# Gathered edge rows split into float32r pieces, and one-hot rows in 16 bits, in a graph layer with attention and experts

## The diff under test

Before, the float32 rows were the weights of the selection matmul, and the selection carried the edge weight. Now ScalarE multiplies each gathered row with its edge weight and writes it rounded to float32r (`high`), VectorE computes the product again and subtracts `high` (`low`), and both are multiplied with a 0/1 selection in float32r, which one VectorE operation makes for a whole group. For the adjacency, the pair's weight is split into three bfloat16 pieces in the starting stage, stored to memory with the two keys, and loaded per tile; VectorE doubles each field into pairs of equal neighbours, makes the one-hot rows in bfloat16 and multiplies the key's row with each of the three pieces; TensorE adds the three products. The build stage holds two buffers of `high` and `low`, the reload stage one. The gather waits move from TensorE to ScalarE, ScalarE's moves are spread between its splits, the next indices are written after the split rather than after the sum, and a whole further group is gathered. To make room, sources are 16-bit, destinations bfloat16, the attention's input tile has one buffer instead of two, and the last convolution's second weight is loaded in its norm stage.

```diff
+            for k in range(RUNS):
+                full = fields_psum[:, k % 2, 2 * P:3 * P].rearrange("p (b q) -> p b q", q=PB)
+                left = rest[:, k % 2, :].rearrange("p (b q) -> p b q", q=PB)
+                high_ew, mid_ew, low_ew = (of_run(k)[:, :, 2 + piece, :] for piece in range(3))
+                dve.wait_ge(high_out, k + 1)
+                nc.vector.tensor_tensor(left, full, high_ew, ALU.subtract).then_inc(rest_out, 1)
+                dve.wait_ge(rest_out, 2 * k + 1)
+                nc.vector.tensor_copy(mid_ew, left).then_inc(rest_out, 1)
+                dve.wait_ge(rest_out, 2 * k + 2)
+                nc.vector.tensor_tensor(low_ew, left, mid_ew, ALU.subtract).then_inc(fields_out, 1)
...
+            by_tile = fields[:, :, :, :].rearrange("p b f q -> p (b f q)")
+            sp.wait_ge(fields_out, RUNS)
+            sp.dma_start(d.fields[:, 0:(T + 1) * TILE_FIELDS], by_tile).then_inc(fields_stored, 16)
+            sp.dma_start(d.fields[:, (T + 1) * TILE_FIELDS:], by_tile[:, 0:TILE_FIELDS]).then_inc(fields_stored, 16)
+            sp.wait_ge(fields_stored, 32)
...
-                n = min(P, PAIRS + AHEAD * PB - k * P)
-                turned_fields = fields_psum[:, k % 2, 0:3 * P].rearrange("p (f e) -> p f e", f=3)
-                act.activation(m.keys[:, :, k * P:k * P + n], turned_fields[:, 0:2, 0:n], ACT.Copy)
-                act.activation(m.pair_ew[:, k * P:k * P + n], turned_fields[:, 2, 0:n], ACT.Copy).then_inc(fields_out, 1)
+                turned_fields = fields_psum[:, k % 2, 0:3 * P].rearrange("p (f b q) -> p b f q", f=3, q=PB)
+                act.activation(of_run(k)[:, :, 0:3, :], turned_fields, ACT.Copy).then_inc(high_out, 1)
...
+        HIGHS = 2 if building else 1
+        high, low = (sb(name, [P, HIGHS, GC, C], F32R) for name in ("high", "low"))
+        sel = sb("sel", [P, 2, GC, W], F32R)
...
+            def split_high(g, j):
+
+                s = j % SLOTS
+                act.wait_ge(gathered[s], (g - s) * (16 * GC // SLOTS) + 16 * GC)
+                act.wait_ge(summed, g + 1)
+                for c in range(GC):
+                    nc.scalar.activation(high[:, j % HIGHS, c, :], rows[:, s, c, :], ACT.Copy, scale=m.ew[:, bass.ds(g * GC + c, 1)])\
+                        .then_inc(high_ready, 1)
...
+                split_high(0, 0)
                 with act.Fori(0, T) as t:
-                    for i in range(BATCHES):
-                        move(t, i)
-                    copy_out(t)
+                    for j in range(G):
+                        if j == G - 1:
+                            copy_out(t)
+                        split_high(t * G + (j + 1), j + 1)
+                        for i in BUILD_AT.get(j, ()):
+                            move(t, i)
...
-                pe.wait_ge(gathered[s], (g - s) * (16 * GC // SLOTS) + 16 * GC)
                 pe.wait_ge(sel_ready, g + 1)
                 pe.wait_ge(added, g + SLOTS - 1)
+                pe.wait_ge(low_ready, g + 1)
                 for b in range(CB):
                     for c in range(GC):
-                        last = nc.tensor.matmul(part[s % 2][:, b, :], rows[:, s, c, b * P:(b + 1) * P], sel[:, s % 2, c, :],
-                                                start=c == 0, stop=c == GC - 1)
+                        for piece, source in enumerate((high, low)):
+                            last = nc.tensor.matmul(part[s % 2][:, b, :], source[:, j % HIGHS, c, b * P:(b + 1) * P], sel[:, s % 2, c, :],
+                                                    start=c == 0 and piece == 0, stop=c == GC - 1 and piece == 1)
...
-                pe.wait_ge(k.hot_ready, t * BATCHES + (i + 1))
+                pe.wait_ge(k.hot_ready, t * BATCHES + (i + 2))
                 pe.wait_ge(k.moved, t * BATCHES + (i + 1))
                 for q in range(PB):
                     at = q % (PB // 2) * KEYS
-                    last = nc.tensor.matmul(k.made[:, i % 2, q // (PB // 2), at:at + KEYS], k.low_hot[:, i % AHEAD, q, :],
-                                            k.key_hot[:, i % AHEAD, q, :], start=True, stop=True)
+                    for piece in range(3):
+                        last = nc.tensor.matmul(k.made[:, i % 2, q // (PB // 2), at:at + KEYS], k.low_hot[:, i % AHEAD, q, :],
+                                                k.key_hot[:, i % AHEAD, piece, q, :], start=piece == 0, stop=piece == 2)
...
             def select(g, s):
 
+                nc.vector.tensor_tensor(sel[:, s % 2, :, :], m.steps[:, 0:W].unsqueeze(1).to_broadcast([P, GC, W]),
+                                        m.dst[:, bass.ds(g * GC, GC)].unsqueeze(2).to_broadcast([P, GC, W]), ALU.is_equal).then_inc(sel_ready, 1)
+
+            def split_low(g, j):
+
+                s = j % SLOTS
+                dve.wait_ge(summed, g + 1)
                 for c in range(GC):
-                    at = bass.ds(g * GC + c, 1)
-                    last = nc.vector.tensor_scalar(sel[:, s % 2, c, :], m.iota[:, 0:W], m.dst[:, at], m.ew[:, at],
-                                                   ALU.is_equal, ALU.mult)
-                last.then_inc(sel_ready, 1)
+                    dve.wait_ge(high_ready, g * GC + (c + 1))
+                    last = nc.vector.scalar_tensor_tensor(low[:, j % HIGHS, c, :], rows[:, s, c, :], m.ew[:, bass.ds(g * GC + c, 1)],
+                                                          high[:, j % HIGHS, c, :].bitcast(F32), ALU.mult, ALU.subtract)
+                last.then_inc(low_ready, 1)
+                index(g + SLOTS, s)
 
             def add(g, j):
                 base = dve.value_load(m.base[0:1, bass.ds(g, 1)], min_val=0, max_val=N - 1)
-                dve.wait_ge(summed, g + 1)
+                dve.wait_ge(summed, g + HIGHS + 1)
                 dve.wait_ge(added, g + SLOTS)
                 to = m.agg[:, :, bass.ds(base, W)]
                 nc.vector.tensor_tensor(to, part[j % 2][:, :, :], to, ALU.add).then_inc(added, 1)
-                index(g + SLOTS, j % SLOTS)
+
+            def dup(t):
+
+                dve.wait_ge(k.fields_loaded, t * 16 + 16)
+                dve.wait_ge(k.hot_ready, t * BATCHES + 1)
+                nc.vector.tensor_copy(k.twice[:, :, :], k.fields[:, :].unsqueeze(2).to_broadcast([P, TILE_FIELDS, 2])).then_inc(k.duped, 1)
 
             def hot(t, i):
 
-                s = i % AHEAD
-                pairs = bass.ds(t * PT + i * PB, PB)
+                s, b = i % AHEAD, i % BATCHES
                 dve.wait_ge(k.built, t * BATCHES + (i + 1))
 
-                def field(f, width):
-                    part = m.pair_ew[:, pairs] if f == 2 else m.keys[:, f:f + 1, pairs].squeeze(1)
-                    return part.unsqueeze(2).to_broadcast([P, PB, width])
+                def field(f, n, width):
+                    part = k.twice[:, (b * FIELDS + f) * PB:(b * FIELDS + f + n) * PB, :]
+                    return part.unsqueeze(2).to_broadcast([P, n * PB, width // 2, 2])
 
                 def steps(width):
-                    return m.iota[:, 0:width].unsqueeze(1).to_broadcast([P, PB, width])
-                keys = k.key_hot[:, s, :, :]
-                nc.vector.tensor_tensor(keys, field(1, KEYS), steps(KEYS), ALU.is_equal).then_inc(k.hit, 1)
-                nc.vector.tensor_tensor(k.low_hot[:, s, :, :], field(0, P), steps(P), ALU.is_equal).then_inc(k.hit, 1)
+                    return m.steps[:, 0:width].rearrange("p (k e) -> p k e", e=2).unsqueeze(1).to_broadcast([P, PB, width // 2, 2])
+
+                def halves(v):
+                    return v.rearrange("p q (k e) -> p q k e", e=2)
+                hits = k.key_hit[:, :, :]
+                dve.wait_ge(k.duped, t + (1 if i < BATCHES else 2))
+                nc.vector.tensor_tensor(halves(k.low_hot[:, s, :, :]), field(0, 1, P), steps(P), ALU.is_equal).then_inc(k.hit, 1)
+                dve.wait_ge(k.hot_ready, t * BATCHES + (i + 1))
+                nc.vector.tensor_tensor(halves(hits), field(1, 1, KEYS), steps(KEYS), ALU.is_equal).then_inc(k.hit, 1)
                 dve.wait_ge(k.hit, t * (2 * BATCHES) + (2 * i + 2))
-                nc.vector.tensor_tensor(keys, keys, field(2, KEYS), ALU.mult).then_inc(k.hot_ready, 1)
+                for piece in range(3):
+                    last = nc.vector.tensor_tensor(halves(k.key_hot[:, s, piece, :, :]), halves(hits), field(2 + piece, 1, KEYS), ALU.mult)
+                last.then_inc(k.hot_ready, 1)
...
+                split_low(0, 0)
+                dup(0)
                 for i in range(AHEAD):
                     hot(0, i)
                 with dve.Fori(0, T) as t:
                     for j in range(G):
                         select(t * G + (j + 1), (j + 1) % SLOTS)
+                        split_low(t * G + (j + 1), j + 1)
+                        if j == DUP_AT:
+                            dup(t + 1)
                         for i in HOT_AT.get(j, ()):
                             hot(t, i)
                         add(t * G + j, j)
...
```

(96 more changed lines are left out.)

39 lines of the change are left out of this document (20 added, 19 removed).

## What the kernel has to compute

```python
def _inst_norm(t):                       # per head, over 64 columns
    mu, var = mean(t), var(t)
    return (t - mu) / sqrt(var + EPS)

def _hconv(x, src, dst, ew, w1, b1, w2, b2, g, b):
    h = relu(x @ w1 + b1)                                  # (6250, 256)
    msg = ew[:, None] * h[src]                             # 206250 edges, dst sorted
    agg = segment_sum(msg, dst, num_segments=6250)
    return relu(_bn(agg @ w2 + b2, g, b))

xn = layernorm(x)
h = relu(_bn(_hconv(xn, ...c1)))
h = _bn(_hconv(h, ...c2))
gnn = relu(h + xn)
mix = mixer(xn)          # k, v = inst_norm; out = q @ (k^T v) / n @ w_out + b_out
x = x + gnn + mix
x = x + experts(layernorm(x))      # top 2 of 8 experts, gelu, hidden 1024
```

## Baseline

| what | value |
|---|---|
| time, median of 3 runs | 4005.59 us (3998.91 to 4011.25) |
| profiled execution: its own time, its span | 4008.28 us, 4006.7 us |
| TensorE (PE) busy | 3454.7 us, 86% |
| VectorE (DVE) busy | 2178.0 us, 54% |
| ScalarE (ACT) busy | 800.5 us, 20% |
| GpSimd (POOL) busy | 2056.0 us, 51% |
| mean granted TensorE clock | 0.932 |
| from 400 to 1000 us (build): PE, DVE, ACT, POOL busy | 600.0, 408.6, 81.3, 448.3 us |
| from 2000 to 2500 us (reload): PE, DVE, ACT, POOL busy | 490.6, 165.6, 54.2, 330.2 us |

### Its profile

How to read it: one execution, slowest core, us unless ns; L and a number is a source line. 1 busy time by engine, 2 the same in 40 slices (tenths; PEclk the granted TensorE clock), 3 DMA queues, 4 the chain that set the end, 5 groups by cost and what they waited for, 6 DMA issues and landing times. The chain is left out here.

```text
span 4006.7 us, 70707 instructions
## 1 busy us (share of the span) xinstructions
PE 3454.7 (86%) x22183; PEld 3236.4 (81%) x22184; DVE 2178.0 (54%) x5241; ACT 800.5 (20%) x1466; POOL 2056.0 (51%) x1904
## 2 busy tenths in 40 slices
PE   0789999999999996799999999999847388989990
PEld 0589999999999993589889989888536388989990
DVE  5776666666666664533333333333266466566665
ACT  0211111111111114310111001011154233323330
POOL 1167777777777750366666666666104412021144
PEclk9889999999999997899999999999867599989995
DMA  4444444444444433544555444454224321121136
GB/s 118 154 139 147 146 143 145 143 144 146 142 144 144 147 120 136 205 159 158 174 177 165 161 159 160 159 178 141 99 83 165 131 74 60 60 78 60 39 106 197
DMA packets 234277, 541.39 MB, mean 135 GB/s; under 512 B 45721, under 2 KB 132664, under 8 KB 230624
## 3 DMA queue, kind: packets, MB, share of 16 engines
q0 software_dynamic: 92416, 254.60, 21.4%
q1 hardware_dynamic: 137693, 281.47, 19.7%
q10 hardware_dynamic: 4072, 4.40, 0.4%
HBM read 384.73 MB, written 155.56 MB: 135 GB/s over the span
## 5 line engine op out<-in xcount | busy, mean ns | idle before, releaser
L630 POOL DMA_INDIRECT sb_build_rows<-h,sb_build_idx x800 | 949.0, 1186 | 344.2 <-issue 197.1
L630 POOL DMA_INDIRECT sb_reload_rows<-h,sb_reload_idx x800 | 768.8, 961 | 537.0 <-DVE sb_reload_idx L815 319.3
L723 PE MATMUL ps_reload_out<-sb_h,sb_reload_adj 128*128 128x256 f32 x2450 | 596.8, 396 | 0.0
L723 PEld LDWEIGHTS ps_reload_out<-sb_h,sb_reload_adj 128*128 128x128 f32 x2450 | 562.4, 304 | 21.8 <-issue 11.7
L723 PE MATMUL ps_build_out<-sb_h,sb_build_adj 128*128 128x256 f32 x2450 | 572.7, 390 | 0.0
L723 PEld LDWEIGHTS ps_build_out<-sb_h,sb_build_adj 128*128 128x128 f32 x2450 | 548.4, 304 | 0.0
L699 PEld LDWEIGHTS ps_reload_part<-sb_reload_sel,sb_reload_rows 128*128 128x128 f32 x3200 | 386.7, 193 | 32.8 <-issue 29.2
L699 PEld LDWEIGHTS ps_build_part<-sb_build_sel,sb_build_rows 128*128 128x128 f32 x3200 | 383.1, 193 | 29.7 <-issue 27.1
L699 PE MATMUL ps_build_part<-sb_build_sel,sb_build_rows 128*128 128x64 f32 x3200 | 382.7, 273 | 26.9 <-DMA sb_build_rows<-h,sb_build_idx 26.9
L699 PE MATMUL ps_reload_part<-sb_reload_sel,sb_reload_rows 128*128 128x64 f32 x3200 | 384.2, 274 | 22.6 <-DVE sb_reload_sel L821 20.8
L709 PE MATMUL ps_build_made<-sb_build_key_hot,sb_build_low_hot 128*128 128x98 f32 x3200 | 376.3, 277 | 0.0
(11 more groups left out here) (314 smaller groups left out, 5156.3 us busy)
## 6 DMA issues: line engine op xcount, KB each, us to landing
adj<-sb_build_adj SPq DMA_DIRECT2D x200, 392.0 KB
sb_reload_adj<-adj SPq DMA_DIRECT2D x25, 3136.0 KB, 11.5
sb_raw<-W POOLq DMA_DIRECT2D x14, 1024.0 KB, 7.2
sb_ex_x<-routed SPq DMA_DIRECT2D x54, 256.0 KB, 2.7
expert_out<-sb_ex_y SPq DMA_DIRECT2D x52, 256.0 KB, 2.2
sb_build_rows<-h,sb_build_idx POOLq DMA_INDIRECT x800, 3.3
sb_reload_rows<-h,sb_reload_idx POOLq DMA_INDIRECT x800, 2.8
h<-sb_h SPq DMA_DIRECT2D x98, 128.0 KB, 1.7
```

The costliest lines, as they stand in the source:

```text
L630: pool.indirect_dma_start(rows[:, s, c, :], None, d.h[:, :], bass.IndirectOffsetOnAxis(ap=idx[:, s, c:c + 1], axis=0)).then_inc(gathered[s ...
L723: last = nc.tensor.matmul(out, blocks(s)[:, :, i], m.h[:, i, :], start=i == 0, stop=i == NT - 1)
```

## Measured

The edit cost 4.5% of the run time.

The kernel after takes 4186.62 us (median, 4185.8 to 4191.36) against 4007.78 us: the ratio is 1.0452, 95% interval 1.0433 to 1.0472. It is slower by 179 us; the forecast was 3930 us.

What follows compares the result with a forecast made beforehand. TensorE was taken to set the pace in both aggregation stages. Build -100, reload -55, storing and start +20 gave about -135 us at most, cut to -75 because half the float32r gain was doubtful: 3930 us, range 3780 to 4070.

Steps and rivals of the forecast that it cites:

- VectorE fits: Build stage: VectorE loses 8 us of selections, gains 11 us of splitting per tile; one-hot set 3.2 to 2.5 us.
- The float32r gain: Selection matmuls, both aggregation stages: a 64-column float32r record takes 0.09 us, saving about 95 us in each stage.
- The adjacency's term: Build stage, TensorE: three bfloat16 records replace two float32 ones per pair, 290 us against 376, 85 us less.
- 100 us of gain: Build stage: gain allowed, since gathers hold GpSimd 949 us plus about 200 us of issuing.
- The single buffer of the reload stage: Reload stage: refilling one buffer, 2.3 us against 3.3 of application, is uncovered at a tile's end; some 40 us lost.
- The rival named for "slower": 16-bit VectorE operations run at the old rate, VectorE needs 55 us per tile, about 4130 us; slower had chance 0.28.
- Field storing and the longer start: Starting stage and storing of the adjacency fields: claimed to add 20 us.

## Review

### Why the prediction was wrong

The change was forecast to save 75 us (3930 us) and cost 179 us. The main cause is the split of the gathered rows: with the 16-bit adjacency alone, selections as before, the kernel took 3899.2 us, so the splits, with the order that they brought, cost 287 us. They made TensorE wait for VectorE, and behind these waits it ran at the lower clock. Runs with parts left out or moved divide the loss:

| part | build stage | reload stage |
|---|---|---|
| after | 1393.5 us | 1248.6 us |
| ScalarE splits before it copies the dense sum out | 1307.4 | 1248.7 |
| and VectorE makes no low part | 1203.5 | 1195.5 |
| no splits at all (16-bit adjacency alone) | 1206.2 | 1147.9 |

So an order on ScalarE costs 86 us of the build stage, and VectorE's subtraction, its work and TensorE's wait for it together, taken out behind that order, 104 us there and 53 us in the reload stage. The subtraction was not taken out alone. The last 48 us of the reload stage stay with ScalarE's half, the single buffer, the float32r matmuls and the moved index writes together; no run takes these apart.

- **"VectorE fits" was the step that failed.** The forecast compared VectorE's sum per tile (8 us of selections less, 11 us of splits more) with TensorE's 51 us, and put waits of TensorE in the build stage at nothing. The sum was too low: the splits took 13.4 us per tile (0.42 us each against the 0.34 assumed), the new selections 3.3 us (eight of 0.41 us) where none were counted, and VectorE was busy 40.3 us of a tile after 34.7 before. The 0.34 us does not follow from its rows either: 1215 ns for 1024 and 975 ns for 784 elements give 0.30 to 0.32 us by their rate, and 0.45 us by the line through both. But even so VectorE was busy only 442 of 600 us. What the sum did not hold is order. VectorE makes splits, selections, one-hot rows, sums and gather indices in one program. ScalarE copied a dense sum, waiting for the tile's last application of the adjacency, ahead of the next split; VectorE stood 8.85 us behind it, and the backlog met the stretch of the next tile where splits and one-hot sets are thickest. TensorE then waited nearly four times per tile, 43 us of 600 in all. Letting ScalarE split before it copies took the time from 4186.6 to 4100.0 us; leaving out the subtraction as well took it to 3980.3 us.

- **The float32r gain was mis-sized.** A 64-column record was taken at 0.09 us, 95 us per stage. It started every 0.11 us, and sixteen took 1.78 us against 1.76 us in float32. The Trainium skill, page "TensorE: Matmul & The Clock Gate", section on weight-path perf modes, says that the fast weight load is on when there are 128 weights and their type is not FP32. Taken by its words that would include float32r; the trace agrees for bfloat16, 47 against 118 ns a record (376.3 us over 3200 before), and not for float32r.

- **The adjacency's term held.** Three bfloat16 records at 0.06 us for two float32 ones were to save 85 us of TensorE; at the 47 ns measured they save about 150 us. The build stage was allowed 100 us of gain before the gathers bind, and that held: alone, the change took it from 1293.2 to 1206.2 us, with GpSimd occupied in 597.6 of 600 us. The reload stage gained 36 us in that kernel, which the forecast did not have. TensorE's twelve waits for its selections there, 20.8 us before, were gone; which of the smaller changes did that was not isolated.

- **The single buffer of the reload stage was right, its price too low.** A wait at the tile's end was forecast, worth 40 us. It is there, 1.41 us in each tile, 35 us in all. What was missed is that TensorE comes out of it at the lower clock: the key and value projection that follows it took 5.50 us against 3.49 us in the mean of the tiles behind the first, 48 us over 24 of them. With no low part to wait for the wait was 0.70 us and the projection 4.43 us.

- **The clock was not in the forecast at all.** In the 600 us of the build stage the records show none at 1.2 GHz before and 116 us after, in 29 stretches that each began 0.1 to 2.7 us behind the end of a wait of TensorE. With ScalarE's order changed and no low part, 14 us were left, and TensorE's busy time for the same records fell from 50.6 to 45.9 us per tile: 4.7 of the 7.7 us saved, the other 3.0 us being the waits themselves. So more than half of what the splits cost a build tile was lost at the lower level, and it went when the waits went. Filling the waits with matmuls that nobody reads cut the 116 us to 61 us but saved only 28 us of 4186.6; the fillers and what idle time was left took 1.9 us more of a tile than the waits had.

- **The rival named for "slower" did not happen.** It was that 16-bit rows would run at the old rate, for 4130 us. A pass of 1024 went from 1215 to 682 ns, so it is luck that its time lies nearer to the 4186.6 us measured than the forecast. The Trainium skill, page "VectorE: DVE Perf Modes", section on what auto-detection checks, says that the doubled mode is taken if every tensor is 16-bit with a step of one; the trace agrees. Field storing and the longer start, put at 20 us, took 14.6 us.

A second buffer for the reload stage was not tried.

### What to carry to other kernels

When work moves to an engine that runs several roles in one program, draw its order over one tile: an average load of 74% did not show that VectorE stood 8.85 us behind another engine and then had 20 us without a pause. Count what a wait costs behind it, too: here TensorE lost more in slower matmuls behind its waits than in the waits. Take a pair of changes apart before judging it: here one half alone made the kernel 2.7% faster, and with the other half added it was 4.5% slower than before. A cheaper number type pays only if a record of that width starts more often, which one timeline of a like matmul bounds but does not show.

### What was not expected of the hardware

- A float32r record of 64 columns started every 0.11 us, as a float32 one did, and the expert stage starts one of 256 columns every 0.12 us; a bfloat16 record of 98 columns cost 47 ns.
- Waits of TensorE that lasted only 0.5 to 2.3 us each, 46 us of 600, came with a mean granted clock of 0.90; with the adjacency alone, waits of up to 1.2 us, 23 us of 600, came with 1.00.
- Not each fall to 1.2 GHz stands behind a wait: with ScalarE's order changed and no low part, four from 400 to 1000 us began 33 to 35 us behind TensorE's last wait of over 0.1 us. No run shows why.
- A 256-element pass from SBUF to SBUF in float32 cost 0.42 us on VectorE (multiply and subtract), and ScalarE's four weighted copies 1.70 us.
